# One more row-picking step for TensorE in each loop of four graph passes

### Which function is being tuned?

```python
# two layers of the first part (sum, then mean)
agg = jax.ops.segment_sum(x[src], dst, num_segments=n_nodes)
agg = agg / jnp.maximum(deg, 1.0)[:, None]
return agg @ Wl + b + x @ Wr
...
# two layers of the last part (maximum)
agg = jax.ops.segment_max(h[src], dst, num_segments=N_NODES)
agg = jnp.where(jnp.isfinite(agg), agg, jnp.zeros_like(agg))
return (h + agg) @ W + b
```

### What does the change do?

`PICKS` goes from four to five picks per loop in the sum passes and from five to six in the maximum passes; POOL fetches one row fewer in those groups, from the second loop on. A sixth set of buffers is made for the second pick of a group: one-hot tiles in a new tile (`hot_more`), number tiles behind the plain output rows of `outs`, a sixth PSUM bank (`hist_ps`). The turned numbers of the second pick now share a quarter of bank 0 with another pick, and ACT copies, waits and numbers one pick of a group before it starts on the next. `sort_half` becomes a second name of `whole`.

```diff
-PICKS = {0: [1, 1, 1, 1], 1: [1, 1, 1, 1], 5: [2, 1, 1, 1], 6: [2, 1, 1, 1]}
+PICKS = {0: [2, 1, 1, 1], 1: [2, 1, 1, 1], 5: [2, 1, 2, 1], 6: [2, 1, 2, 1]}
+UNITS = RING + 2
...
-        sort_half = sb("sort_half", [P, P])
+        hot_more = sb("hot_more", [P, NB * P // 2])
...
+        sort_half = whole
...
-        HOT_AT[5] = HOT_AT[6] = [(work, u * HOT) for u in range(RING)] + [(bias_flat, 0)]
+        HOT_AT[0].append((hot_more, 0))
+        HOT_AT[1].append((hot_more, 0))
+        HOT_AT[5] = HOT_AT[6] = [(work, u * HOT) for u in range(RING)] + [(hot_more, 0), (bias_flat, 0)]
...
-        pick_at = [arena[:, PICK_AT + u * (NP + P // 2):] for u in range(RING)] + [bias_flat[:, HOT:]]
+        OUT_END = RING * GROUP * D
+        pick_at = ([arena[:, PICK_AT + u * (NP + P // 2):] for u in range(RING)]
+                   + [outs[:, OUT_END + u * (NP + P // 2):] for u in range(UNITS - RING)])
...
-                     for b in (bank[1], bank[2], bank[3], cin_ps, cout_ps)]
-        source_bank = [bank[0][0:NP, u * P:(u + 1) * P] for u in range(RING)] + [hist_ps[0:NP, 0:P]]
+                     for b in (bank[1], bank[2], bank[3], cin_ps, cout_ps, hist_ps)]
+        source_bank = [bank[0][0:NP, (u % RING) * P:(u % RING + 1) * P] for u in range(UNITS)]
...
-            return [(s, GROUP - 1), (RING, GROUP - 2)][:picks(k, s)]
+            return [(s, GROUP - 1), (RING + s // 2, GROUP - 2)][:picks(k, s)]
...
-                for u, j in units(k, s):
+                for i, (u, j) in enumerate(units(k, s)):
                     at = it * (RING * GROUP) + (s * GROUP + j)
                     act.copy(pick_src[u], src_i[:, bass.ds(at, 1)].to_broadcast([P, NP])).then_inc(s_col, 1)
-                for i, (u, _) in enumerate(units(k, s)):
                     act.wait_ge(s_across, n + (i + 1))
```

### Where does the old version spend its time?

The page is one execution under the profiler, slowest core; times in us unless marked ns, Lnnn a source line. Parts: engine busy times, 40 slices in busy tenths (PEclk is TensorE's granted clock), DMA queues, the critical chain, the costliest instruction groups (busy, mean ns, idle before and its releaser), DMA issues.

```text
span 8378.4 us, 68014 instructions
## 1 busy us (share of the span) xinstructions
PE 3149.5 (38%) x15108; PEld 1685.1 (20%) x15108; DVE 5600.6 (67%) x10686; ACT 2320.3 (28%) x6710; POOL 5440.2 (65%) x5372
## 2 busy tenths in 40 slices
PE   3676656666500000110000020000037777667776
PEld 1333333333300000000000010000023444334443
DVE  5566646667477777657777857888875555455564
ACT  0000000000255555435555534555530000000000
POOL 4767767777466666556666646666646666676665
PEclk9778767778755555555555555555557888778887
DMA  2323222333244444334444434444422333222332
GB/s 80 95 94 97 93 81 94 96 94 99 84 137 141 140 140 143 114 120 139 142 143 139 136 105 139 139 145 140 139 64 94 96 96 96 83 88 96 96 96 84
DMA packets 371897, 929.28 MB, mean 111 GB/s; under 512 B 107787, under 2 KB 140629, under 8 KB 371751
## 3 DMA queue, kind: packets, MB, share of 16 engines
q0 software_dynamic: 220208, 517.27, 22.6%
q1 hardware_dynamic: 151543, 410.66, 12.8%
HBM read 520.70 MB, written 406.64 MB: 111 GB/s over the span
## 4 chain that ended last, share of the span: by engine, by line
issue 22%; DVE 19%; PE 18%; POOL 17%; another core or an unknown queue 16%; ACT 3%; DMA 2%; SPq 1%; DVEq 0%; ACTq 0%; POOLq 0%
POOL arena L1653 17%; PE banks_ps L1393 9%; DVE work L789 4%; PE cin_ps L1393 3%; DVE outs L656 2%; DVE pair_ps L749 2%; PE cout_ps L1393 2%; DVE work L672 2%; DVE pair_ps L746 2%; DVE UA L751 1%; DVE work L785 1%; PE banks_ps L1357 1%; PE banks_ps L1382 1%; DMA arena<-table,near_idx 1%
## 5 line engine op out<-in xcount | busy, mean ns | idle before, releaser
L1653 POOL DMA_INDIRECT arena<-table,near_idx x5002 | 5050.9, 1010 | 2293.1 <-issue 1525.1
L1393 PE MATMUL banks_ps<-arena,work 125*128 125x384 bf16 x6750 | 1512.2, 372 | 618.7 <-issue 514.6
L1370 PE MATMUL cin_ps<-ident,tails 128*128 128x128 f32 x9 | 2.7, 439 | 3670.7 <-DVE tails L911 3670.7
L1143 ACT ACTIVATE arena<-banks_ps,tile_base 125x128 bf16<-125x128 f32 x432 | 158.7, 367 | 3501.5 <-remote 2390.0
L1393 PEld LDWEIGHTS banks_ps<-arena,work 125*128 125x128 bf16 x6750 | 703.9, 107 | 1340.9 <-issue 969.9
L672 DVE TENSOR_TENSOR work<-arena 125x640 bf16<-125x640 bf16 x1890 | 911.9, 483 | 39.5 <-ACT arena L1143 33.5
L789 DVE TENSOR_TENSOR_SCAN work<-banks_ps,work 128x1024 f32<-128x1024 f32 x336 | 769.5, 2290 | 11.5
L1370 PEld LDWEIGHTS cin_ps<-ident,tails 128*128 128x128 f32 x9 | 1.5, 212 | 3671.9 <-DVE tails L911 3671.9
L746 DVE COPY_PREDICATED pair_ps<-near_late,pair_ps 128x896 f32<-128x896 uint8 x336 | 368.4, 1096 | 530.7 <-remote 302.7
L656 DVE SCALAR_TENSOR_TENSOR outs<-outs,same,arena 128x128 f32<-128x128 f32 x1568 | 542.6, 346 | 226.4 <-DMA arena<-table,near_idx 184.6
L682 DVE TENSOR_REDUCE arena<-banks_ps 128x128 f32<-128x384 f32 x324 | 178.7, 551 | 706.5 <-remote 652.5
(11 more groups left out here) (243 smaller groups left out, 5107.5 us busy)
## 6 DMA issues: line engine op xcount, KB each, us to landing
rows_plain<-outs SPq DMA_DIRECT2D x448, 448.0 KB
rows_att<-outs SPq DMA_DIRECT2D x336, 504.0 KB
arena<-table,near_idx POOLq DMA_INDIRECT x5002
table<-arena SPq DMA_DIRECT2D x18, 500.0 KB
qtable<-arena SPq DMA_DIRECT2D x33, 250.0 KB
table<-H SPq DMA_DIRECT2D x24, 250.0 KB
arena<-qtable,near_idx POOLq DMA_INDIRECT x168
arena<-rows_plain,last_i POOLq DMA_INDIRECT x100, 3.3
```

What stands on the lines that cost most here:

```text
L1393: ins = pe.matmul(pick_bank[u], hot_src[k][u][:, t, :], parts3[:, :, t, :], start=(t == 0), stop=(t == NB - 1))
L1653: pool.indirect_dma_start(dst, None, tab, bass.IndirectOffsetOnAxis(ap=idx, axis=0))\
```

### What were the times without the change?

| | |
|---|---|
| median of 3 runs | 8408.47 us (8389.42 to 8429.7) |
| the profiled execution's own time | 8380.07 us |
| its span | 8378.4 us |
| PE / weight loads busy | 3149.5 us (38%) / 1685.1 us (20%) |
| DVE busy | 5600.6 us (67%) |
| ACT busy | 2320.3 us (28%) |
| POOL busy | 5440.2 us (65%) |
| POOL row fetches of all passes, L1653 | 5002, mean 1010 ns |
| one-hot piece on DVE, L672 | 1890, mean 483 ns |
| sum of a pick's three parts on DVE, L682 | 324 on `banks_ps`, mean 551 ns |
| numbering on ACT, L1143 | 432, mean 367 ns |

### What did the forecast say?

POOL and PE were taken to share the limit, POOL's time plus one idle stretch setting the loop period. About 145 us gained from fetches and about 143 us lost to crawls cancel, giving 8,420 us, range 8,270 to 8,610.

### Faster or slower?

New time over old: 1.0034, so close to no change.

The changed kernel took 8426.86 us (median) against 8395.97 us for the kernel before on the same chips: ratio 1.0034, 95% interval 1.0024 to 1.0045. So it is about 30 us slower, within half a per cent. The profiled execution has a span of 8423.5 us.

The account below looks back on a forecast made before the run.

Parts of the forecast that it names:

- a small addition: Sum and maximum passes: ACT's numbering of picks one by one adds a little; no size given.
- two terms that cancel: Sum and maximum passes: about 145 us gained from fewer fetches against about 143 us lost to added PE crawls and POOL idling.
- 108 fetches fewer are worth 145 us of POOL's time: Four sum and maximum passes, 27 loops: 108 fetches taken out at 1.33 to 1.41 us each save about 145 us.
- the fetch term: The gain from 108 fetches taken out of POOL's work in the four passes, about 145 us.
- POOL's time plus one idle stretch sets the period: Sum and maximum loops: PE crawls until POOL clears its backlog, so POOL's work plus one idle stretch gives the loop time.
- More matmuls want more crawls, 143 us in all: Four passes: 150 instead of 125 picking matmuls per loop want about 1.2 crawls and POOL idle stretches, together about 143 us.
- The crawl is elastic and not of fixed length: PE's slow stretch once per loop, about 1 us before each matmul, lasts until POOL falls idle.
- the fixed crawl's time: Rival: fixed-length crawl, PE alone sets the period; 4.3 us more on three passes' loops, about 8,750 us; no separate chance.

### Why the time came out as forecast, and why the sum behind it did not

**The main cause of the outcome is the order in which ACT numbers two picks of a group.** The forecast called it a small addition to two terms that cancel. Put alone into the kernel before, with every pick and fetch as it was, it made the kernel 0.36% slower (interval 0.18 to 0.55%), as much as the whole change, 0.34%. Taken out of the maximum passes of the changed kernel (ACT copies both picks' numbers before it waits, and the second pick turns in a bank of its own), it turned the ratio from 1.0034 to 0.9913 (0.9891 to 0.9935): about 1.2%, some 100 us. So with both copies first the added picks made the kernel about 0.9% faster, and the hand-over between ACT and PE ate that. In the second sum pass the same order cost nothing that could be seen (34.82 us per loop with it, 34.76 without), and there POOL waits less than once in two loops. The place of the second turn in PSUM changed together with the order in these runs, so the two are shown as one.

The waits of POOL in the maximum passes grew from 248 to 350 us, and with both copies first they were 244. One part of this could have been read before the change: where POOL has run out of indices, what ACT does from PE's signal to the staging is a stretch in which POOL stands still (the staging is ACT's copy of the indices that POOL waits for). Before, that was 0.51 us for two picks (both turned ahead); with the trip to PE and back between them it is 1.76 us, 1.25 us more. But only 34 of the 107 waits came before a group with two picks, which makes some 43 us. The waits before groups with one pick rose from 35 to 73, and with both copies first to 50 only. A likely reason is that PE, too, stands still until ACT copies the second pick (154.7 us in 28 waits within 800 us, 4.5 us in 3 with both copies first) and falls behind; that this sets off the further waits is argued, not shown by itself.

**"108 fetches fewer are worth 145 us of POOL's time."** Mis-sized: the fetch term was counted at the old length. The page has 5050.9 us for 5002 fetches before and 5044.4 us for 4894 after, 6.5 us less, to which some 32 us of pauses come (108 at 0.30). The fetches that remain went from 1010 to 1031 ns, in the four passes by 31 to 58 ns. A fetch with no DVE instruction beside it took 0.944 us in every pass, before and after, and such fetches fell from 30% to 22%. It is DVE's `tensor_tensor` instructions that count, the one-hot comparisons above all: in the changed kernel's sum and maximum passes a fetch beside DVE's reductions alone took 0.944 us as well (151 of them), beside its instructions for the running row alone 0.955 (43), and beside those together with `tensor_tensor` instructions 1.111 (1,194). With four of the added pick's five comparisons left out the mean went back to 1015 ns, which shows the cause. The Trainium skill, page "SBUF — State Buffer", section "Who interferes with whom", says that VectorE and GpSimd share one pair of ports under an exclusive lock, so that one blocks while the other holds it; the lengths here agree with such blocking, and no run here shows the port itself. The same section of the Trainium skill reports that a `tensor_tensor` was not seen to stall a DMA; here such instructions stand beside the long fetches, and the measurement decides.

**"POOL's time plus one idle stretch sets the period."** This step fell. With four of the added pick's five comparisons left out the fetches were 77 us shorter and POOL's idle time 129 us longer, with no gain that can be told from zero against the changed kernel. So time won on POOL came back as waiting. The reading that fits is a ring: POOL needs indices from ACT, ACT needs PE's turn, and at some groups (up to 2.0 per loop on average) PE's signal comes only when POOL is idle.

**"More matmuls want more crawls, 143 us in all."** A crawl is a stretch in which PE leaves about 1 us before each matmul; POOL's waits are counted here in its place. The forecast had about 1.2 crawls per loop, each with an idle stretch of POOL. POOL waited 1.0 and 0.4 times per loop in the sum passes and 2.0 times in the maximum passes, and its waits went from 396 to 475 us: 79 us more, not 143. In the sum passes, for which 24 and 70 us more were forecast, they fell by 15 and 8 us; in the maximum passes they grew by 102 us where 49 were forecast. The latter goes with the hand-over: with both copies first the same six picks per loop had 244 us of waits, no more than the kernel before (248), though 1.7 of them per loop instead of 1.3.

**"The crawl is elastic and not of fixed length."** Borne out. With 25 matmuls more per loop the sum passes took no longer, and 8,750 us, the fixed crawl's time, did not come. With two rests of POOL per loop the kernel took 1.0158 times the kernel before; with a fixed crawl and the rests on top some 1.066 had been expected. What the forecast missed is that a late signal goes with the crawl: PE's turn, recorded at 7958.38 us, let ACT go on at 7969.08 only. The Trainium skill, page "Runtime: NRT & Kernel Launch", section "Instruction fetch mechanics", says that a taken branch whose target is not at hand makes an engine wait for its instructions. No run here shows such a wait, and it would not by itself explain this one: PE's picking matmuls and its turn are recorded as done by 7958.76, and ACT and DVE, which waited for them, both went on at 7969.0 to 7969.1. What holds the signal back, or whether the recorded times of the matmuls are too early, is open.

So the number was right, 8,420 against 8,427, by luck: its terms were each wrong. The gain from fetches was too large, the loss from crawls too large in the sum passes and too small in the maximum passes, and the numbering, which decided the outcome, was taken for a trifle.

### What carries over to other kernels?

When work is shared out between engines, look first at the hand-overs that the new buffers force, and count them at the place where the critical wait ends: here a trip that took 1.25 us longer, at two places per loop behind waits that gate a third engine, cost about 1.2% of the kernel, more than the 0.9% that the work taken off POOL brought. A second buffer that lets both requests go out before the first answer gave that back; in this kernel a bank for it was free. And where engines run in a ring, do not book the time taken off one of them as a gain: ask what its next wait is for.

### What was not expected of the hardware?

PE's signals to ACT and DVE were recorded some 10 us after the work in the loop shown of the changed kernel's second maximum pass (7958.76 to 7969.05 us), while POOL issued indirect fetches without a break, and came 2 us after POOL's last fetch (7967.02 to 7969.05). An indirect fetch of 128 rows took 0.944 us of POOL in each pass when DVE did nothing beside it, and 1.07 to 1.15 us on average in the changed kernel's passes, where DVE works 23 to 27 us of a loop; its reductions alone did not lengthen a fetch (0.944 us).
